# A spectral and spatial convolution pair on eight cores: the row transform cut into two halves of 128 image rows

## The chip, the cores and the metric

The kernel runs on one Trainium2 chip, on 8 cores. Each core computes one image of the batch of 8 and nothing is exchanged between cores. The metric is the device time in microseconds of the slowest core, and the figure quoted for a kernel is the median of its runs.

## What is computed

```python
def _L0_conv_ref(u, w_pos_r, w_pos_i, w_neg_r, w_neg_i):
    b, h, w, c = u.shape                       # 8, 256, 256, 64
    u_ft = jnp.fft.rfft2(u, axes=(1, 2))
    top = einsum('bxyi,ioxy->bxyo', u_ft[:, :32, :32, :], w_pos)
    bot = einsum('bxyi,ioxy->bxyo', u_ft[:, h - 32:, :32, :], w_neg)
    out_ft = zeros; out_ft[:, :32, :32] = top; out_ft[:, h - 32:, :32] = bot
    return jnp.fft.irfft2(out_ft, s=(h, w), axes=(1, 2))

x = x + _L0_conv_ref(_gn(x), ...)              # _gn: group norm, 32 groups of 2 channels, over the image
x = x + conv3x3(_gn(x), kernels)               # NHWC, 64 -> 64 channels, padding 1
```

Everything is float32. Only 64 x 32 modes of each channel carry the first layer's result.

## The kernel before

The program has three phases in time. `phase_a` (L236) takes the image through a forward transform of its rows and columns and keeps 64 x 32 modes. `phase_m` (L523) multiplies them with 64 MB of weights, which stream from HBM. `phase_b` (L770), the phase that the change touches, turns the modes back into pixels, adds the image, and applies the second norm and the 3x3 convolution. It works on 32 image pieces of 8 rows, numbered h, and on 33 blocks of outputs, numbered k.

Every engine has its own list of instructions, written out by hand, and semaphores join them. The order inside each list is thus what matters. The parts are:

- `over_kx(d)` (L894, matmuls at L904): the row transform, back over kx. The stationary operand is one pair of channels of `om` (128x128), the moving one is the table `eh` (128 x 256 image rows). Before, one group d holds CT = 4 calls of 256 columns and fills two PSUM banks. There are NT = 8 groups, and the groups take turns on the bank pairs 4-5, 6-7 and 2-3. Each float32 call appears in the profile as two matmul records and two weight loads.
- `take_t(d)`: ScalarE (L1013) and VectorE (L1129) copy the group from PSUM into `th`, each a half in two instructions of 64x512. For a group in `T_ACT` ScalarE copies both halves in four.
- `over_ky(h)` (L908, matmuls at L921): the column transform of one piece of 8 rows, 4 calls (8 records) into two banks. Before, the pieces alternate between banks 0-1 and 2-3, and a piece waits only until the pieces two before it have been added (`y_added`). The first one waits for all eight groups of `th`.
- `first_parts` and `add_pixels(h)` (VectorE, L1146 and L1139): add the image to a piece. `parts(h)` (GpSimd, L1228 to L1230) forms the sums and differences of neighbouring pixels. `high` (ScalarE, L1022 and L1026) and `low` (VectorE, L1162 and L1157) split them into two float16 parts.
- `product(k, i)` (matmuls at L949): the convolution, four parts a block, in banks 4 to 7. `plus_minus` (ScalarE, L1036), `join_sums` (VectorE, L1173) and `join_sides` (L1183) make the outputs of a block.

The scalar chain runs beside the row transform: the variance (VectorE), `norm_sum` (TensorE, L892), `frobenius` (VectorE, L1094), a root on ScalarE (L997), `scales` (VectorE, L1100 to L1114), `scaled_weights` (ScalarE, L1001), `centre` (VectorE, L1121), `high_weights` (ScalarE, L1005), and the low part of the weights (GpSimd, L1234).

VectorE's list in the fill is: `first_parts(0)`, `first_parts(1)`, `add_pixels(1)`, `low_first(0)`, `low_first(1)`, `add_pixels(2)`, `add_pixels(3)`. The change leaves it so. In a block of the loop TensorE issues two parts of the product, `over_ky(k + 4)`, and the other two parts. VectorE issues `join_sides(k - 1)`, `low(k + 1)`, `join_sums(k)`, `add_pixels(k + 4)`.

Of the kernel before, what the change touches and what calls it, by code (L numbers as in the profile page):

```python
# [769 lines left out]
def phase_b(nc, x_b, out, late_consts_in, ps, con, halves, taps, w_sq, dev0, om, oc, xc, terms, stat):  # L770
# [23 lines left out]
    CT = 4  # L794
    NT = C // 2 // CT
    T_BANKS = (4, 6, 2)
    T_ACT = (1,)
    N_TDVE = NT - len(T_ACT)
    t_bank_of = lambda d: T_BANKS[d % len(T_BANKS)]
# [3 lines left out]
    y_bank_of = lambda h: 2 * (h % 2)  # L803
    with ExitStack() as ctx:
# [34 lines left out]
        def banks_of(h):  # L839
            return ps[:, y_bank_of(h):y_bank_of(h) + 2, :].rearrange("p b (k w) -> p (b k) w", k=2)  # L840
# [10 lines left out]
        def t_views(d, a, e):  # L851

            src = ps[64 * a:64 * a + 64, t_bank_of(d):t_bank_of(d) + 2, :]
            src = src.rearrange("p b (i m e r) -> p e m r (b i)", i=2, m=NH, e=2)[:, e, :, :, :]
            c = C // 2 * a + CT * d
            return th[64 * e:64 * e + 64, :, :, c:c + CT], src

# [26 lines left out]
        def _(pe):  # L884
# [9 lines left out]
            def over_kx(d):  # L894

                if d == T_BANKS.index(2):
                    pe.wait_ge(oc_even, 1)
                    pe.wait_ge(oc_odd, 1)
                if d >= len(T_BANKS):
                    before = d - len(T_BANKS)  # L900
                    pe.wait_ge(t_act, before + 1)
                    pe.wait_ge(t_dve, before + 1 - sum(i <= before for i in T_ACT))
                for i in range(CT):
                    last = nc.tensor.matmul(ps[:, t_bank_of(d) + i // 2, i % 2 * H:(i % 2 + 1) * H],  # L904
                                            om[:, CT * d + i, :, :, :].rearrange("p a f y -> p (a f y)"), eh, start=True, stop=True)
                last.then_inc(t_done, 1)

            def over_ky(h):  # L908

                if h == 0:  # L910
                    pe.wait_ge(squares_done, 1)
                    pe.wait_ge(fro_ready, 1)
                    pe.wait_ge(t_act, NT)
                    pe.wait_ge(t_dve, N_TDVE)
                if h >= 2:

                    pe.wait_ge(y_added, h)
                for k in range(2):
                    for e in range(2):
                        mine = slice(64 * e, 64 * e + 64)  # L920
                        last = nc.tensor.matmul(ps[:, y_bank_of(h) + e, k * W:(k + 1) * W],  # L921
                                                th[mine, h, 2 * k:2 * k + 2, :].rearrange("p r c -> p (r c)"), fi[mine, :],
                                                start=True, stop=True)
                last.then_inc(y_done, 1)

            def product(k, i):
# [6 lines left out]

                if k > 0 and i == 1:
# [23 lines left out]
            for d in range(2):  # L958
                over_kx(d)
            group_sums()  # L960
            for d in range(2, 4):
                over_kx(d)
            norm_sum()
            for d in range(4, NT):
                over_kx(d)
            for h in range(LEAD):
                over_ky(h)
            for k in range(NBLK):
                for i in ORDER[:2]:
                    product(k, i)  # L970
                if k + LEAD < NH:
                    over_ky(k + LEAD)
                for i in ORDER[2:]:
# [3 lines left out]
        def _(act):  # L977
# [67 lines left out]
            root_fro()  # L1045
            take_t(3)
            take_t(4)
            scaled_weights()
            take_t(5)
            high_weights()  # L1050
            take_t(6)
            take_t(7)
            high_first(0)
            high_first(1)
            high(1)
            for k in range(NBLK):
                plus_minus(k)
                if k + 2 < NH:
                    high(k + 2)

        @block.vector
        def _(dve):
# [127 lines left out]
            variance()  # L1190
            take_t(2)
            frobenius()
            take_t(3)
            scales()
            take_t(4)
            centre()
            for d in range(5, NT):
                take_t(d)
# [69 lines left out]
```

## Time and profile before

| what | value |
|---|---|
| median of 3 runs | 528.01 us |
| the profiled execution's own time | 527.47 us |
| its span, slowest core (core 7) | 525.7 us |
| spans of the eight cores | 522.8 to 525.7 us |
| TensorE busy | 418.7 us (80%) |
| VectorE busy | 416.8 us (79%) |
| GpSimd busy | 221.6 us (42%) |
| ScalarE busy | 174.1 us (33%) |
| mean granted TensorE clock | 0.80 to 0.81 on every core |

The span is the time from the first to the last instruction on a core. The profiled execution's time is 1.8 us above its span, and 0.5 us below the median of the runs. The shares are averages over three phases with different limits; `phase_b` runs from about 267 us to the end.

### The profile page before, as it was taken

The page shows a single profiled execution, that of the slowest core. Times are in us where ns is not written, and L with a number is a line of the kernel's source. Part 1 is how long each engine was busy: PE and PEld are TensorE (multiplying, and loading weights), DVE is VectorE, ACT ScalarE, POOL GpSimd, SP SyncE. Part 2 cuts the span into 40 slices and gives each one's busy share as a digit, 9 for nine tenths or more (in the row PEclk, how much of TensorE's full clock was granted, in tenths as well). Part 3 has the DMA queues.
Part 4 walks back from the last instruction along what each step waited for, and adds up shares of the span by engine and source line. Part 5 has one row for each costly group of instructions (what it writes and reads, how often), then busy time and mean ns, then how long its engine had stood idle before and what let it go on. Part 6 is the DMA issues. An engine that isn't in the chain of part 4 may idle for free. (4 is left out here: it accounts for less than half of the span.)

```text
span 525.7 us, 5637 instructions; the slowest of 8 cores (522.8 to 525.7 us)
## 1 busy us (share of the span) xinstructions
PE 418.7 (80%) x2103; PEld 174.7 (33%) x2103; DVE 416.8 (79%) x512; ACT 174.1 (33%) x188; POOL 221.6 (42%) x103
## 2 busy tenths in 40 slices
PE   0685797566575756676687799999999999999996
PEld 0221353111211201021076344445444444545453
DVE  1687673699999886686658899877877788999995
ACT  0576612100200200020065444533543454555551
POOL 0046500000000000000001799988898888999950
PEclk9999998686776665565588588888888889999999
DMA  8999999999999999999452324433442344552223
GB/s 229 346 337 339 340 339 334 344 342 341 344 340 326 334 347 340 344 342 340 140 140 101 122 99 140 162 138 143 160 150 91 120 160 161 160 161 80 81 80 132
DMA packets 24299, 119.17 MB, mean 227 GB/s; under 512 B 3280, under 2 KB 3664, under 8 KB 11984
## 3 DMA queue, kind: packets, MB, share of 16 engines
q1 hardware_dynamic: 24272, 118.81, 66.5%
q8 instruction: 17, 0.28, 0.2%
q14 instruction: 10, 0.08, 0.1%
HBM read 101.89 MB, written 16.91 MB: 226 GB/s over the span
## 5 line engine op out<-in xcount | busy, mean ns | idle before, releaser
L1234 POOL TENSOR_TENSOR b_wl<-b_wt,b_wh 128x1024 f16<-128x1024 f32 x1 | 2.1, 2127 | 219.3 <-ACT b_wh L1005 219.3
L1162 DVE SCALAR_TENSOR_TENSOR b_zl<-b_vb,b_sc,b_zh 128x2048 f16<-128x2048 f32 x31 | 87.5, 2823 | 2.2 <-ACT b_zh L1022 2.2
L949 PE MATMUL ps<-b_zh,b_wh 128*128 128x512 f16 (+2 forms) x288 | 85.0, 387 | 3.0 <-DVE b_zl L1157 1.9
L949 PE MATMUL ps<-b_zl,b_wh 128*128 128x512 f16 (+2 forms) x288 | 84.8, 387 | 0.0
L949 PE MATMUL ps<-b_zh,b_wl 128*128 128x512 f16 (+2 forms) x288 | 84.7, 386 | 0.0
L1036 ACT ACTIVATE b_pm<-ps,stat,b_sc 128x512 f32<-128x512 f32 (+1 forms) x66 | 47.2, 766 | 110.8 <-PE ps L949 97.7
L588 PE MATMUL ps<-room,cst 128*32 128x512 f32 x256 | 47.1, 848 | 35.0 <-DVE cst L695 21.4
L1228 POOL TENSOR_TENSOR b_vb<-b_yb 128x1024 f32<-128x1024 f32 x31 | 61.6, 1987 | 25.9 <-DVE b_yb L1139 25.6
L1230 POOL TENSOR_TENSOR b_vb<-b_yb 128x512 f32<-128x512 f32 x31 | 72.5, 2338 | 0.0
L588 PE MATMUL ps<-late,cst 128*32 128x512 f32 x256 | 49.7, 886 | 26.2 <-DVE cst L695 9.8
L1022 ACT ACTIVATE b_zh<-b_vb,b_sc 128x2048 f16<-128x2048 f32 x31 | 62.0, 1999 | 12.2 <-POOL b_vb L1230 12.2
L703 DVE TENSOR_TENSOR m_picked<-ps,cst 128x512 f32<-128x512 f32 x64 | 43.4, 700 | 28.2 <-PE ps L588 27.2
L1229 POOL TENSOR_TENSOR b_vb<-b_yb 128x512 f32<-128x512 f32 x31 | 65.1, 2100 | 0.0
L706 DVE TENSOR_REDUCE om<-m_picked 128x64 f32<-128x1024 f32 x32 | 61.5, 1920 | 1.1
L1183 DVE SCALAR_TENSOR_TENSOR b_ob<-ps,b_sc,b_ob 128x1024 f32<-128x1024 f32 (+1 forms) x33 | 41.4, 1256 | 24.5 <-PE ps L949 24.1
L921 PE MATMUL ps<-cst,b_th 64*128 64x256 f32 x256 | 41.8, 453 | 4.6 <-DVE b_yb L1146 1.8
L1173 DVE SCALAR_TENSOR_TENSOR b_ob<-ps,b_sc,b_pm 128x1024 f32<-128x1024 f32 (+1 forms) x33 | 41.2, 1248 | 1.3 <-ACT b_pm L1036 1.3
L353 PE MATMUL ps<-room,cst 128*64 128x512 f32 x128 | 31.9, 631 | 12.7 <-DMA room<-x 9.6
L949 PEld LDWEIGHTS ps<-b_zh,b_wl 128*128 128x128 f16 x288 | 30.1, 105 | 33.8 <-issue 19.6
L949 PEld LDWEIGHTS ps<-b_zl,b_wh 128*128 128x128 f16 x288 | 30.1, 104 | 33.9 <-issue 19.7
L949 PEld LDWEIGHTS ps<-b_zh,b_wh 128*128 128x128 f16 x288 | 27.2, 102 | 41.3 <-issue 25.5
L510 POOL TENSOR_TENSOR late<-late 128x2048 f32<-128x2048 f32 x5 | 22.7, 4550 | 39.8 <-ACT late L397 39.8
(147 smaller groups left out, 377.6 us busy)
## 6 DMA issues: line engine op xcount, KB each, us to landing
room<-w_all SPq DMA_DIRECT2D x32, 1024.0 KB, 12.6
late<-w_all SPq DMA_DIRECT2D x32, 1024.0 KB, 12.5
room<-x SPq DMA_DIRECT2D x16, 1024.0 KB, 18.5
b_xt<-x_b SPq DMA_DIRECT2D x16, 1024.0 KB, 5.7
out<-b_ob SPq DMA_DIRECT2D x32, 512.0 KB, 3.1
cst<-constants SPq DMA_DIRECT2D x1, 680.5 KB, 7.3
kw<-kernels SPq DMA_DIRECT2D x2, 144.0 KB, 7.4
cst<-constants SPq DMA_DIRECT2D x1, 229.5 KB, 12.3
```

Source lines behind the costliest of these rows:

```text
L588: last = nc.tensor.matmul(ps[32 * tq:32 * tq + KB * NCOL, M0 + g % BANKS, :], st[:, n % 2, KB * tq:KB * (tq + 1), :].rearrange("p k n -> p ...
L703: nc.vector.tensor_tensor(picked[:, n % 2, k, :, :], ps[:, M0 + g % BANKS, :].rearrange("p (i o) -> p i o", i=KI), mask, ALU.mult).then_in ...
L706: nc.vector.tensor_reduce(om[:, :, :, 0, n], picked[:, n % 2, :, :, :].rearrange("p k i (a o) -> p o a (k i)", a=2), AX.X, ALU.add).then_i ...
L921: last = nc.tensor.matmul(ps[:, y_bank_of(h) + e, k * W:(k + 1) * W], th[mine, h, 2 * k:2 * k + 2, :].rearrange("p r c -> p (r c)"), fi[mi ...
L949: last = nc.tensor.matmul(ps[:, CV + i, at * PH:(at + len(pairs)) * PH], w[:, part, 2 * side:2 * side + 2, :].rearrange("p q o -> p (q o)" ...
L1022: nc.scalar.activation(z_slot(zh, h), v_slot(h), ACT.Copy, scale=col["rstd"]).then_inc(z_hi, 1)
L1036: last = nc.scalar.activation(pm[:, side, 0:n], ps[:, CV + 1, 0:n], ACT.Identity, scale=scale, bias=mean)
L1162: v.scalar_tensor_tensor(z_slot(zl, h), v_slot(h), col["rstd"], z_slot(zh, h), ALU.mult, ALU.subtract).then_inc(z_lo, 1)
L1183: v.scalar_tensor_tensor(both, ps[:, CV + 2:CV + 4, 0:n], col["inv_f"], both, ALU.mult, ALU.add).then_inc(out_joined, 1)
L1228: nc.gpsimd.tensor_tensor(vb[:, h % VB, :, 0:2, :], cols[:, :, :, 0:PH], cols[:, :, :, 1:1 + PH], ALU.subtract)
L1229: nc.gpsimd.tensor_tensor(vb[:, h % VB, :, 2, :], even, odd, ALU.add)
L1230: nc.gpsimd.tensor_tensor(vb[:, h % VB, :, 3, :], even, odd, ALU.subtract).then_inc(v_made, 1)
```

## The change

The row transform is cut by image rows. A group now holds CT = 8 calls of 128 columns, again two banks; groups 0 to 3 make image rows 0 to 127, groups 4 to 7 make rows 128 to 255, which only the pieces h >= 16 read. Groups 0 to 3 are issued ahead of `over_ky(0)`, groups 4 and 5 between the first column transforms, and groups 6 and 7 in blocks 2 and 5 of the loop. Groups 1, 4, 5, 6 and 7 are copied by ScalarE alone. Banks 2-3 are now kept for late groups, so all column transforms share banks 0-1 and each waits until the piece before it has been added. ScalarE's list in the head is reordered: `scaled_weights` stands before `take_t(3)`, `high_weights` after it, `take_t(4)` between `high_first(0)` and `high_first(1)`, and `take_t(5)` behind them. On VectorE, `frobenius` stands before `take_t(2)`, and `scales` and `centre` before `take_t(3)`.

```diff
-    CT = 4
-    NT = C // 2 // CT
-    T_BANKS = (4, 6, 2)
-    T_ACT = (1,)
-    N_TDVE = NT - len(T_ACT)
-    t_bank_of = lambda d: T_BANKS[d % len(T_BANKS)]
+    CT = 8
+    NTH = C // 2 // CT
+    HH = H // 2
+    T_BANKS = (4, 6, 2, 4, 6, 4, 2, 2)
+    T_ACT = (1, 4, 5, 6, 7)
+    T_AT = {2: 6, 5: 7}
+    t_before = lambda d: max((i for i in range(d) if T_BANKS[i] == T_BANKS[d]), default=None)
+    n_dve = lambda d: sum(i not in T_ACT for i in range(d + 1))
 ...
-    y_bank_of = lambda h: 2 * (h % 2)
 ...
-            return ps[:, y_bank_of(h):y_bank_of(h) + 2, :].rearrange("p b (k w) -> p (b k) w", k=2)
+            return ps[:, 0:2, :].rearrange("p b (k w) -> p (b k) w", k=2)
 ...
+            c = C // 2 * a + CT * (d % NTH)
+            m = NH // 2 * (d // NTH)
+            return th[64 * e:64 * e + 64, m:m + NH // 2, :, c:c + CT], src
 ...  (over_kx)
-                if d >= len(T_BANKS):
-                    before = d - len(T_BANKS)
-                    pe.wait_ge(t_act, before + 1)
-                    pe.wait_ge(t_dve, before + 1 - sum(i <= before for i in T_ACT))
+                if t_before(d) is not None:
+                    pe.wait_ge(t_act, t_before(d) + 1)
+                    pe.wait_ge(t_dve, n_dve(t_before(d)))
                 for i in range(CT):
-                    last = nc.tensor.matmul(ps[:, t_bank_of(d) + i // 2, i % 2 * H:(i % 2 + 1) * H],
-                                            om[:, CT * d + i, :, :, :].rearrange("p a f y -> p (a f y)"), eh, start=True, stop=True)
+                    last = nc.tensor.matmul(ps[:, T_BANKS[d] + i // 4, i % 4 * HH:(i % 4 + 1) * HH],
+                                            om[:, CT * (d % NTH) + i, :, :, :].rearrange("p a f y -> p (a f y)"),
+                                            eh[:, d // NTH * HH:(d // NTH + 1) * HH], start=True, stop=True)
 ...  (over_ky)
-                    pe.wait_ge(t_act, NT)
-                    pe.wait_ge(t_dve, N_TDVE)
-                if h >= 2:
-                    pe.wait_ge(y_added, h)
+                if h % (NH // 2) == 0:
+                    d = NTH * (h // (NH // 2) + 1) - 1
+                    pe.wait_ge(t_act, d + 1)
+                    pe.wait_ge(t_dve, n_dve(d))
+                if h >= 1:
+                    pe.wait_ge(y_added, h + 1)
 ...  (product)
+                if k == 0 and i == ORDER[0]:
+                    pe.wait_ge(t_act, T_BANKS.index(2, NTH))
 ...  (TensorE's list)
-            for d in range(2):
-                over_kx(d)
+            over_kx(0)
+            over_kx(1)
             group_sums()
-            for d in range(2, 4):
-                over_kx(d)
+            over_kx(2)
             norm_sum()
-            for d in range(4, NT):
-                over_kx(d)
-            for h in range(LEAD):
-                over_ky(h)
+            over_kx(3)
+            over_ky(0)
+            over_kx(4)
+            over_ky(1)
+            over_kx(5)
+            over_ky(2)
+            over_ky(3)
             for k in range(NBLK):
 ...
                     over_ky(k + LEAD)
+                if k in T_AT:
+                    over_kx(T_AT[k])
 ...  (ScalarE's list)
             root_fro()
+            scaled_weights()
             take_t(3)
+            high_weights()
+            high_first(0)
             take_t(4)
-            scaled_weights()
+            high_first(1)
             take_t(5)
-            high_weights()
-            take_t(6)
-            take_t(7)
-            high_first(0)
-            high_first(1)
             high(1)
 ...
                     high(k + 2)
+                if k in T_AT:
+                    take_t(T_AT[k])
 ...  (VectorE's list)
             variance()
+            frobenius()
             take_t(2)
-            frobenius()
+            scales()
+            centre()
             take_t(3)
-            scales()
-            take_t(4)
-            centre()
-            for d in range(5, NT):
-                take_t(d)
```

## Rows read from the trace of the kernel before

**Rows 1.** The page: its 40 slices, for TensorE and its granted clock.
```profile
PE   0685797566575756676687799999999999999996
PEclk9999998686776665565588588888888889999999
```

**Rows 2.** Busy time by stage, core 7: PE, PEld, DVE, ACT, POOL, then granted clock.
```profile
275.30:285.60 10.30, 8.72 (x37) 7.07 (x35) 8.90 (x24) 7.99 (x13) 2.13 (x1) 0.81 0.38 143
285.60:296.30 10.70, 5.81 (x32) 3.86 (x32) 9.20 (x12) 2.30 (x2) 3.90 (x2) 0.68 0.21 67
303.00:433.00 130.00, 130.00 (x593) 59.38 (x592) 108.58 (x70) 58.51 (x52) 114.78 (x55) 0.81 0.37 135
438.00:496.00 58.00, 58.00 (x318) 28.31 (x317) 57.90 (x37) 30.86 (x30) 56.54 (x27) 1.00 0.39 128
```

**Rows 3.** The chain that ended last, core 7: start, duration, what.
```profile
324.10 1.27 PE ps L921 x8
325.37 6.41 PE ps L949 x30
...
470.43 1.06 PE ps L921 x8
471.50 5.30 PE ps L949 x30
```

**Rows 4.** Timeline of the head, core 7: start, duration, engine, line, idle before.
```profile
275.34 8.67 PE L904 MATMUL ps<-cst,om 128*128 128x256 f32 x32
275.52 0.16 DVE L1094 TENSOR_TENSOR b_sc<-ps,w_sq 128x1 f32<-128x1 f32 x1 [0.83 <-PE ps L892]
278.96 1.15 ACT L1001 ACTIVATE b_wt<-taps,b_sc 128x1024 f32<-128x1024 f32 x1
280.15 0.71 DVE L1121 SCALAR_TENSOR_TENSOR b_wt<-cst,b_sc,b_wt 64x128 f32<-64x128 f32 x2 [0.32 <-ACT b_wt L1001]
284.05 1.40 DVE L1129 COPY b_th<-ps 64x512 f32<-64x512 f32 x2 [0.33 <-PE ps L904]
285.59 2.39 PE L921 MATMUL ps<-cst,b_th 64*128 64x256 f32 x16 [1.58 <-DVE b_th L1129]
```

**Rows 5.** TensorE records of 128x128 weights with few and many columns: windows, groups.
```profile
62.00:69.00 7.00, 6.97 (x64) 6.97 (x64) 4.76 (x7) 4.36 (x8) 1.02 (x1) 1.00 0.99 336
91.00:91.80 0.80, 0.69 (x4) 0.61 (x4) 0.02 (x2) 0.00 (x0) 0.00 (x0) 0.81 0.96 307
L311 PE MATMUL ps<-a_gh,cst 128*128 128x512 f32 x16 | 8.6, 699 | 0.0
```

**Rows 6.** Timeline of the fill, core 7.
```profile
287.03 0.69 DVE L1146 TENSOR_TENSOR b_yb<-ps,b_xt 128x512 f32<-128x512 f32 x1 [1.58 <-issue]
289.04 0.68 DVE L1146 TENSOR_TENSOR b_yb<-ps,b_xt 128x512 f32<-128x512 f32 x1
291.03 1.22 DVE L1139 TENSOR_TENSOR b_yb<-ps,b_xt 128x1024 f32<-128x1024 f32 x1
292.17 4.11 DVE L1157 SCALAR_TENSOR_TENSOR b_zl<-b_vb,b_sc,b_zh 128x1024 f16<-128x1024 f32 x2
296.20 2.34 DVE L1139 TENSOR_TENSOR b_yb<-ps,b_xt 128x1024 f32<-128x1024 f32 x2
```

**Rows 7.** Half clock: core 4's first column transforms, then core 7's first product.
```profile
284.30 3.63 PE L921 MATMUL ps<-cst,b_th 64*128 64x256 f32 x16 [1.58 <-DVE b_th L1129]
286.32 0.69 DVE L1146 TENSOR_TENSOR b_yb<-ps,b_xt 128x512 f32<-128x512 f32 x1 [2.17 <-issue]
...
284.60:288.00 3.40, 3.33 (x16) 2.42 (x14) 1.65 (x4) 0.00 (x0) 0.00 (x0) 0.50 0.00 0
...
292.00:302.00 10.00, 7.75 (x26) 3.75 (x28) 7.82 (x6) 3.62 (x4) 9.60 (x6) 0.50 0.47 154
```

**Rows 8.** Timeline of the loop late in the run, core 7.
```profile
473.37 1.21 DVE L1139 TENSOR_TENSOR b_yb<-ps,b_xt 128x1024 f32<-128x1024 f32 x1
...
476.73 1.13 PE L921 MATMUL ps<-cst,b_th 64*128 64x256 f32 x8
```

More of the change, by code:

```diff
@@ L851, in t_views @@
         def t_views(d, a, e):
[L853 to L856, printed above, removed]
+            src = ps[64 * a:64 * a + 64, T_BANKS[d]:T_BANKS[d] + 2, :]
+            src = src.rearrange("p b (i m e r) -> p e m r (b i)", i=CT // 2, m=NH // 2, e=2)[:, e, :, :, :]
+            c = C // 2 * a + CT * (d % NTH)
+            m = NH // 2 * (d // NTH)
+            return th[64 * e:64 * e + 64, m:m + NH // 2, :, c:c + CT], src
         @block.sync
@@ L920, in over_ky @@
                         mine = slice(64 * e, 64 * e + 64)
-                        last = nc.tensor.matmul(ps[:, y_bank_of(h) + e, k * W:(k + 1) * W],
+                        last = nc.tensor.matmul(ps[:, e, k * W:(k + 1) * W],
                                                 th[mine, h, 2 * k:2 * k + 2, :].rearrange("p r c -> p (r c)"), fi[mine, :],
```

## The prediction

> **What bounds the kernel now.** I read the page first. TensorE is idle part of the time in slices 20 to 22 and then busy without a gap to the last slice, and its clock line stands at 8 there, dips to 5 in slice 22, and goes to 9 near 433 us [rows 1]. The busy time by stage says the same in figures: between 303 and 433 us TensorE is busy 130.00 of 130.00 us, between 438 and 496 us 58.00 of 58.00, at a granted clock of 0.81 and 1.00. VectorE and GpSimd have room in the first stretch (108.6 and 114.8 of 130) and hardly any in the second (57.9 and 56.5 of 58) [rows 2]. The chain of waits runs through the whole loop on TensorE: 1.27 us of column transform and 6.41 us of product a block, 7.68 together, and 1.06 + 5.30 = 6.36 us at full clock [rows 3]. So from the first product on, at 296.3 us, the end is set by two things only: when the first product starts, and how much TensorE work follows it at which clock. The change moves both. A cheaper copy on ScalarE or VectorE in the loop is worth nothing.
>
> Ahead of the first product TensorE is not full. In 275.3 to 285.6 us it is busy 8.7 of 10.3 us, and in 285.6 to 296.3 us 5.8 of 10.7 [rows 2]. The second gap is the fill, a chain over VectorE. That is the free TensorE time that could take work: 1.6 + 4.9 = 6.5 us.
>
> **The cost of a group.** A group of the row transform is 8 records of 256 columns before: 32 of them take 8.67 us at clock 0.81, 0.27 each, 2.13 us a group [rows 4]. After, it is 16 records of 128 columns and 16 weight loads. The trace has no such record, so I bound it. Below: 64 records of another kind (float32 transposes) with 128x128 weights and 128 columns take 6.97 us at full clock, 0.109 each, which is 0.134 at 0.81, so a group of 16 is 2.15 us. The four records with a single column take 0.69 us at 0.81, some 0.14 each after the first's start, which is what a weight load costs when no columns hide it; 16 of these are 2.2 us [rows 5]. And records of 512 columns take 8.6 / 16 = 0.54 us [rows 5], twice the 0.27 of 256 columns: time goes with the columns and the load is hidden behind them. So 128 columns take 0.13 and the load 0.14, and whichever is longer shows: I take 0.14, 2.2 us a group, an extra of 0.1. Above: if load and columns did not overlap, 0.14 + 0.13 = 0.27 us a record and 4.3 us a group.
>
> The Trainium skill speaks against the overlap: TensorE: Matmul & The Clock Gate, Part 3 (The mechanism), says that a weight load overlaps matmuls in flight only when the row groups differ, and here both use all 128 rows. The proportion of 0.27 to 0.54 us for 256 and 512 columns does not agree with it. By the rule the sum would be that of the last rival below.
>
> **The head, up to the first column transform.** Before, it starts at 285.59 us on core 7, right behind the last copy of VectorE (284.05 + 1.40) [rows 4]. After, it needs four groups and the copies of group 3. Groups 0 to 3 end at 267.07 + 4 x 2.1 = 275.6 us, with the first three at about 273.3. The sum that counts is the scalar chain, because the copies of group 3 now stand behind it on both engines. `norm_sum` comes after three groups, so `frobenius`, at 275.52 before [rows 4], comes at 273.7. Then VectorE copies group 2 (1.40, to 275.2) while ScalarE copies its half and takes the root (to 275.35). `scales` took about 1.4 us and ends at 276.8. `scaled_weights` 1.15 us, to 278.0; `centre` 0.71 us, to 278.75; VectorE's copy of group 3 1.40 us, to 280.15 [rows 4]. First column transform at 280.3 us: 5.3 us earlier than before. All weights are ready by 282.5, well before the product, so they cost nothing; the image's loads are under way from 267 us as before and cost nothing either.
>
> **The fill, from the first column transform to the first product.** Before, this takes 296.33 - 285.59 = 10.7 us. The steps are [rows 6]: first addition at +1.44 (287.03), second at +3.45 (289.04), `add_pixels(1)` at +5.44 (291.03), the two low parts from +6.6 to +10.6, and the product starts at once, because columns 2 and 3 had only to wait for `add_pixels(1)`. After, with one pair of banks: `over_ky(1)` waits for the second addition, +4.18 (group 4 runs meanwhile and is done by +3.5), so `add_pixels(1)` starts at +5.6 instead of +5.44 and ends at +6.85. The low parts follow, +10.9; they overlap the GpSimd work as before, and ScalarE's copy of group 4 (four instructions, 2.4 us) delays the second high part to about +8.2, less than the low part would have waited for anyway. Now the new wait: `over_ky(3)` needs `y_added` of piece 2, and `add_pixels(2)` stands behind `low_first(1)` in VectorE's list, 1.17 us (half of 2.34, [rows 6]), +12.1. Then `over_ky(3)` 1.27 us, and only behind it, in TensorE's list, the product: +13.4. The fill grows from 10.7 to 13.4 us, and 2.7 of the 5.3 us are given back. Product at 293.7 us, 2.6 earlier. Group 5 lies in the wait for the low parts, free.
>
> **The clock in the head.** Core 4 shows what a longer pause does: its clock was at half behind the pause ahead of the column transforms, and the first addition came 2.02 us after the start of `over_ky(0)` (286.32 - 284.30) rather than 1.44 [rows 7]. On core 7 the clock is at half from 292 to 302 us, so 5.7 us of the first product ran at half [rows 7]. After the change TensorE pauses from 275.6 to 280.3 us, longer than any pause of the head before, and again some 3.5 us ahead of `over_ky(3)`. I expect half clock for `over_ky(0)` and group 4 (about +1 us on the chain) and again from the second pause on, for some 4 us of product instead of 5.7. That last is a gain of 1.7 x (1 - 0.5 / 0.81) = 0.65 us. Net: product at 294.7 us, 1.6 earlier, plus 0.65 from the clock: 2.3 us gained.
>
> **What is added to the loop.** Groups 6 and 7 stand on an engine without a gap: 2 x 2.2 = 4.4 us at 0.81. Nothing hides them. Their copies, 4 x 0.6 = 2.4 us each on ScalarE, lie beside it: ScalarE is busy 58.5 of 130 us there [rows 2], and TensorE does two product parts (3.2 us) and a third before it needs `plus_minus` of the next block. `product` of block 0 waits for the copy of group 5, done by about 292 us, ahead of it.
>
> **The sum.** 4.4 - 2.3 = 2.1 us late at 433 us. The loop then runs at full clock, and what was shifted behind that point shrinks by 5.30 / 6.41 = 0.83: 1.75 us. Span 525.7 + 1.75 = 527.5, own time 529.2; the median of the runs stands 0.5 above the profiled execution, so I predict 529.8 us against 528.0.
>
> **The rivals.**
> - *The half clock does not come back* (chance 0.2). The fill is denser with group 4 and 5 in it. If `over_ky(0)` and the first product both run at 0.81, the product starts 2.6 us early and the 5.7 x 0.38 = 2.2 us that half clock costs before are saved: 4.4 - 4.8 = -0.4 us, about 527.6. For it: more TensorE work between 282 and 290 us. Against it: both pauses are long.
> - *More half clock* (0.15): groups 4 and 5 and three stages of the product at half. Group 4 then ends at +5.4 rather than in the shadow, group 5 takes 3.5 us, and `over_ky(3)` 0.8 more; product at 296, no gain at all, 4.4 + 1 us: 532.5.
> - *The single pair of banks binds the loop* (0.07). `over_ky(k + 4)` now waits for `add_pixels(k + 3)`. At full clock this ends at 473.37 + 1.21 = 474.6, and the column transform starts at 476.73 [rows 8], a slack of 2.1 us, and at 0.81 nearly 4. It decides only if VectorE comes over 2.1 us late. VectorE is full there (57.9 of 58), with a cycle a little longer than TensorE's 6.36, but over ten blocks that is under 1 us. If it binds, VectorE's excess shows, about 1 us: 531.
> - *Loads do not overlap at 128 columns* (0.05), the slower side. A record is 0.27, a group 4.3 us, 2.15 more. `norm_sum` comes after three groups, 6.4 us later, and the column transform with it. Group 4 outlasts its shadow by 1.5, groups 6 and 7 add 4.3, group 5 is absorbed. 2.1 + 6.4 + 1.5 + 4.3 = 14.3, x 0.83 = 11.9 us: 540. It passes 2% from about nine tenths of a load that shows.
> - *Something else* (0.03).
>
> That the change does not do what it says is excluded by the program: groups 6 and 7 are issued in the loop.
>
> **How the numbers follow.** The forecast has 0.5. Its own range, from the bounds of clock and load, is 528 to 532. The range 525.5 to 535 takes in the first three rivals and a part of the fourth (loads that show for a third), and leaves out little over 1 in 10. About 2% is what a measurement of this kernel can tell from no change; that is 517.4 to 538.6 us. No case ends below; the fourth rival and half of the unnamed end above: faster 0.02, within 2% 0.92, slower 0.06.
>
> **What would show it.** Right: L921 starts near 280.3 us on core 7; L904 groups of 16 records take 2.1 to 2.3 us at 0.81; in the fill TensorE waits for VectorE's L1139 ahead of the last L921, and the first L949 stands right behind that at 293.5 to 296; in the loop two blocks are 2.2 us longer and the others 7.68; the chain stays on TensorE. Wrong: records of L904 apart by 0.27 us, waits of L921 for L1139 in the loop, a first product before 293, or a clock that rises at another time than 433 us.

## The result, and the profile after

The changed kernel takes 530.57 us (median of 7 runs) beside 528.01 us before (7 runs); the ratio is 1.0046 [1.0025, 1.0066]. On a second chip it was 530.86 beside 529.0, 1.0033 [1.0016, 1.005]. So it is 1.7 to 2.4 us slower, well within 2%; forecast were 529.8 us and 1.8 us slower. In some executions of either kernel the cores of a die ran at a lower clock and the time was up to 548 us; the ratios leave these out. The profiled execution's own time is 531.17 us, its span 529.4 us on core 2. Two of its cores ended at 501.3 and 505.5 us; what that is stands in the last section. Core 7, the one read before, has a span of 526.7 us (525.7 before).

The page of the changed kernel, on core 2, answers to [rows 1]:

```profile
span 529.4 us, 5767 instructions; the slowest of 8 cores (501.3 to 529.4 us)
PE   0787898457577656657587799999999999999996
PEclk9988888677776676575576688888888889999999
```

The picture is the same: a head with pauses and a low clock, then TensorE full to the end, and the clock going up in the same slice. The timeline of the changed kernel on core 7, from the row transform to the first product (columns as in [rows 4]):

```profile
266.48 4.19 PE L905 MATMUL ps<-cst,om 128*128 128x128 f32 x32 [0.36 <-PEq L546]
272.86 2.40 PE L905 MATMUL ps<-cst,om 128*128 128x128 f32 x16
276.28 1.15 ACT L1012 ACTIVATE b_wt<-taps,b_sc 128x1024 f32<-128x1024 f32 x1 [1.51 <-DVE b_sc L1125]
277.46 0.71 DVE L1132 SCALAR_TENSOR_TENSOR b_wt<-cst,b_sc,b_wt 64x128 f32<-64x128 f32 x2 [1.22 <-ACT b_wt L1012]
278.20 1.40 DVE L1140 COPY b_th<-ps 64x512 f32<-64x512 f32 x2
279.75 2.08 PE L925 MATMUL ps<-cst,b_th 64*128 64x256 f32 x8 [4.49 <-DVE b_th L1140]
281.76 3.38 PE L905 MATMUL ps<-cst,om 128*128 128x128 f32 x16
286.46 1.23 DVE L1150 TENSOR_TENSOR b_yb<-ps,b_xt 128x1024 f32<-128x1024 f32 x1 [0.45 <-PE ps L925]
287.60 4.11 DVE L1168 SCALAR_TENSOR_TENSOR b_zl<-b_vb,b_sc,b_zh 128x1024 f16<-128x1024 f32 x2
291.63 1.21 DVE L1150 TENSOR_TENSOR b_yb<-ps,b_xt 128x1024 f32<-128x1024 f32 x1
292.89 1.34 PE L925 MATMUL ps<-cst,b_th 64*128 64x256 f32 x8 [2.86 <-DVE b_yb L1150]
294.17 0.70 PE L956 MATMUL ps<-b_zh,b_wh 128*128 128x512 f16 x2
```

L905 is now the row transform, L925 the column transform, L956 the product, L1150 `add_pixels`. The row transform starts at 266.48 us. Before, it started 0.59 us later on this core:

```profile
267.07 4.16 PE L904 MATMUL ps<-cst,om 128*128 128x256 f32 x16 [0.35 <-PEq L546]
```

The change touches nothing ahead of that point, and in the trace of the kernel before the eight cores start it between 264.8 and 267.1 us, so these 0.59 us are not its doing. The first column transform starts at 279.75 us (285.59 before), with 4.49 us of pause ahead of it. The last one of the fill waits 2.86 us for `add_pixels(2)`, which stands behind the low parts (L1168), and the product follows right behind it at 294.17 us (296.33 before). So 5.8 us are won ahead of the fill, 5.25 of them by the change, and 2.2 us are left behind it, 1.6 by the change.

Busy time by stretch of the same core (columns as in [rows 2]):

```profile
275.30:279.70 4.40, 0.00 (x0) 0.00 (x0) 2.86 (x12) 3.27 (x4) 0.04 (x1) 0.66 0.48 203
279.75:288.00 8.25, 8.25 (x44) 6.88 (x45) 5.56 (x10) 3.89 (x6) 2.21 (x2) 0.64 0.00 0
294.20:298.00 3.80, 3.80 (x13) 1.51 (x12) 3.07 (x2) 3.36 (x3) 3.80 (x3) 0.53 0.13 17
300.00:432.00 132.00, 132.00 (x613) 62.77 (x611) 100.62 (x68) 60.55 (x58) 107.02 (x55) 0.81 0.36 130
436.00:496.00 60.00, 60.00 (x327) 29.25 (x326) 59.02 (x37) 30.53 (x28) 58.50 (x28) 1.00 0.40 132
```

The clock (the column ahead of the DMA share) falls in the first pause, comes back, falls again behind the second pause, and stands at 0.81 and 1.00 later, as before. The first product runs at half clock for 3.8 us where it was 5.7 [rows 7]. That is core 7. On core 2, the slowest, and on cores 5 and 6, `over_ky(3)` is at half too:

```profile
294.65 2.08 PE L925 MATMUL ps<-cst,b_th 64*128 64x256 f32 x8 [2.87 <-DVE b_yb L1150]
```

The chain of waits of core 7 (start, length, what) has this for a block of the loop, the block with group 6, and the block with group 7:

```profile
306.98 6.41 PE ps L956 x24
313.38 1.27 PE ps L925 x8
314.66 2.35 PE ps L905 x16
317.00 6.30 PE ps L956 x24
323.31 1.27 PE ps L925 x8
...
338.67 1.27 PE ps L925 x8
339.95 2.35 PE ps L905 x16
348.60 1.27 PE ps L925 x8
```

A block without a group is 6.41 + 1.27 = 7.68 us, as before. From one column transform to the next, the blocks with a group take 323.31 - 313.38 = 9.93 and 348.60 - 338.67 = 9.93 us. The group's own piece is 2.35 us, but the product behind it is 6.30 instead of 6.41, so a group adds 2.25 us.

And these are all of TensorE's waits from 275 to 520 us on that core (total, times, longest):

```profile
PE ps L925 <- DVE b_th L1140: 4.5, 1, 4.5
PE ps L925 <- DVE b_yb L1150: 2.9, 1, 2.9
```

No wait of the loop is among them. The account of core 7, stage by stage, beside what was forecast:

| stage, us | before | after | forecast change | measured change |
|---|---|---|---|---|
| start of the row transform | 267.07 | 266.48 | 0 | -0.6 |
| from there to the first column transform | 18.52 | 13.27 | -5.3 | -5.25 |
| from there to the first product | 10.74 | 14.42 | +3.7 | +3.7 |
| from there to the end of the span | 229.37 | 232.53 | +3.4 | +3.2 |

The forecast of the last row is 4.4 for the groups less 0.65 for the clock, less the 0.35 that its factor of 0.83 takes off 2.1 us. Together the three stages forecast 1.75 us and measured 1.6; with its earlier start, core 7 ended 1.0 us later than before. The last row has a piece of chance too: on this core the clock rises at 433.6 us where it rose at 435.5 before, which is worth some 2 x 0.17 = 0.3 us by the factor of 0.83.

The mean of the six cores at 0.81 in this execution is 5.0 us less, 4.2 more and 3.6 more than the mean of the eight cores before in the three stages, 2.8 us in all: on three of them the fill is about 1 us longer than on core 7, with `over_ky(3)` at half clock.

### The profile page after: what moved, and what is told of

It is laid out like the page before. It is cut to its first block and busy times, and to the rows that moved or that the text cites. A ratio compares the mean times of both kernels' runs of the same rounds, so it can differ in the third digit from the quotient of the medians.

```text
span 529.4 us, 5767 instructions; the slowest of 8 cores (501.3 to 529.4 us)
## 1 busy us (share of the span) xinstructions
PE 426.8 (81%) x2167; PEld 182.6 (34%) x2167; DVE 405.7 (77%) x504; ACT 178.7 (34%) x196; POOL 217.6 (41%) x103
## 5 line engine op out<-in xcount | busy, mean ns | idle before, releaser
L956 PE MATMUL ps<-b_zh,b_wh 128*128 128x512 f16 (+2 forms) x288 | 84.7, 386 | 1.2 <-DVE b_ob L1194 1.0
L956 PE MATMUL ps<-b_zl,b_wh 128*128 128x512 f16 (+2 forms) x288 | 84.6, 386 | 0.0
L956 PE MATMUL ps<-b_zh,b_wl 128*128 128x512 f16 (+2 forms) x288 | 84.1, 384 | 0.0
L1173 DVE SCALAR_TENSOR_TENSOR b_zl<-b_vb,b_sc,b_zh 128x2048 f16<-128x2048 f32 x31 | 81.6, 2631 | 0.0
L1236 POOL TENSOR_TENSOR b_vb<-b_yb 128x1024 f32<-128x1024 f32 x31 | 61.7, 1991 | 35.0 <-DVE b_yb L1150 34.7
L588 PE MATMUL ps<-late,cst 128*32 128x512 f32 x256 | 48.2, 861 | 28.1 <-DMA late<-w_all 10.2
L1238 POOL TENSOR_TENSOR b_vb<-b_yb 128x512 f32<-128x512 f32 x31 | 70.5, 2273 | 0.0
L1237 POOL TENSOR_TENSOR b_vb<-b_yb 128x512 f32<-128x512 f32 x31 | 63.1, 2036 | 0.0
L925 PE MATMUL ps<-cst,b_th 64*128 64x256 f32 x256 | 42.2, 454 | 7.3 <-DVE b_th L1140 4.5
L353 PE MATMUL ps<-room,cst 128*64 128x512 f32 x128 | 36.4, 712 | 9.5 <-DMA room<-x 7.0
L956 PEld LDWEIGHTS ps<-b_zl,b_wh 128*128 128x128 f16 x288 | 30.1, 104 | 33.8 <-issue 19.0
L956 PEld LDWEIGHTS ps<-b_zh,b_wl 128*128 128x128 f16 x288 | 30.0, 104 | 33.6 <-issue 19.0
L956 PEld LDWEIGHTS ps<-b_zh,b_wh 128*128 128x128 f16 x288 | 27.2, 103 | 38.9 <-issue 25.0
L1150 DVE TENSOR_TENSOR b_yb<-ps,b_xt 128x1024 f32<-128x1024 f32 x31 | 37.5, 1210 | 3.0 <-PE ps L925 3.0
```

Of the source, the lines that this page charges most:

```text
L588: last = nc.tensor.matmul(ps[32 * tq:32 * tq + KB * NCOL, M0 + g % BANKS, :], st[:, n % 2, KB * tq:KB * (tq + 1), :].rearrange("p k n -> p ...
L925: last = nc.tensor.matmul(ps[:, e, k * W:(k + 1) * W], th[mine, h, 2 * k:2 * k + 2, :].rearrange("p r c -> p (r c)"), fi[mine, :], start=T ...
L956: last = nc.tensor.matmul(ps[:, CV + i, at * PH:(at + len(pairs)) * PH], w[:, part, 2 * side:2 * side + 2, :].rearrange("p q o -> p (q o)" ...
L1173: v.scalar_tensor_tensor(z_slot(zl, h), v_slot(h), col["rstd"], z_slot(zh, h), ALU.mult, ALU.subtract).then_inc(z_lo, 1)
L1236: nc.gpsimd.tensor_tensor(vb[:, h % VB, :, 0:2, :], cols[:, :, :, 0:PH], cols[:, :, :, 1:1 + PH], ALU.subtract)
L1237: nc.gpsimd.tensor_tensor(vb[:, h % VB, :, 2, :], even, odd, ALU.add)
```

## The experiments

Each kernel ran beside the kernel before on the same chip; the number of that one is given each time, as chips differ by some us.

**The change itself, again.** No edit.

> The changed kernel itself, unedited, beside the others on the same chip. Both theories: 1.0046 of the kernel before, as first measured, 530 us on a chip where the kernel before takes 527.5 to 528.

530.86 us (12 runs) beside 529.0 (23), ratio 1.0033 [1.0016, 1.005]. The cores at clock 0.81 have a mean span of 526.95 us beside 525.50: 1.45 us. By stages, the eight cores of its trace take 5.4 us less, 3.7 more and 3.5 more than those of the kernel before in its trace, 1.8 us in all.

**The third column transform late.** The wait of 2.86 us in the fill is taken off the product's path: piece 3 moves into block 0, piece 4 to its end.

```diff
-            over_ky(3)
...
-                if k + LEAD < NH:
+                if k == 0:
+                    over_ky(3)
+                elif k + LEAD < NH:
...
+                    if k == 0:
+                        over_ky(LEAD)
```

> The changed kernel with over_ky(3) moved behind the first two product parts of block 0 (over_ky(4) to the end of that block, add_pixels(3) behind low(1)). Theory (the new wait of over_ky(3) for add_pixels(2) holds the first product for 2.9 us): the first L949-type product starts at 291.5 us instead of 294.2 on core 7, right behind the low parts; over_ky(3) then costs its 1.3 us in the loop. Net 1.4 x 0.83 = 1.2 us less than the changed kernel, about 529.2 us. Rival (GpSimd and the high parts of piece 1 would hold the second block anyway): the product starts early and TensorE waits at block 1; no change, 530.4 us.

529.86 us (14 runs) beside 527.28 (17), ratio 1.0057 [1.0027, 1.0087]: no gain over the change. The timeline of core 3 shows both halves of it:

```profile
291.39 0.63 PE L956 MATMUL ps<-b_zh,b_wh 128*128 128x512 f16 x2 [1.72 <-DVE b_zl L1171]
...
300.14 1.59 PE L925 MATMUL ps<-cst,b_th 64*128 64x256 f32 x8 [1.68 <-DVE b_yb L1153]
301.66 1.03 PE L956 MATMUL ps<-b_zh,b_wh 128*128 128x512 f16 x2
```

The product starts at 291.4 us, at 0.81 rather than at half clock. But 9 us later TensorE stands again, since piece 4 needs the banks of piece 3, whose addition comes behind a low part in VectorE's list, and behind the pause the clock is at half. What is won at the start of the product is given back one block later. The forecast of this edit (529.2 us) had the earlier product and missed this wait.

**Groups 4 and 5 in the first pause.** They need nothing but banks, and the pause ahead of `over_ky(0)` is 4.5 us.

```diff
-    T_BANKS = (4, 6, 2, 4, 6, 4, 2, 2)
+    T_BANKS = (4, 6, 2, 4, 6, 2, 2, 2)
...  (product)
-                    pe.wait_ge(t_act, T_BANKS.index(2, NTH))
+                    pe.wait_ge(t_act, 5)
...
             over_kx(3)
-            over_ky(0)
             over_kx(4)
-            over_ky(1)
             over_kx(5)
+            over_ky(0)
+            over_ky(1)
             over_ky(2)
```

> The changed kernel with groups 4 and 5 ahead of over_ky(0), in TensorE's 4.5 us pause (group 5 in banks 2-3). Theory (the pause drops the clock, and half clock lengthens over_ky(0) and group 4): the clock stays at 0.81, the first addition comes 1.44 us after over_ky(0) instead of 2.17, over_ky(1) need not wait for group 4, the first product starts 1.2 us earlier, at 293.0; but the fill is emptier and half clock reaches further into the first product, as before the change, for 0.5 us of loss: 529.6 us. Rival (the clock falls all the same, since TensorE still waits for VectorE): over_ky(0) at half clock, group 4 out of the way only, product 0.6 us earlier, no change beyond noise, 530 us.

529.37 us (7 runs) beside 527.28: no different from the change. The timeline of core 7:

```profile
273.15 6.67 PE L905 MATMUL ps<-cst,om 128*128 128x128 f32 x48
279.95 1.34 PE L925 MATMUL ps<-cst,b_th 64*128 64x256 f32 x8
284.13 1.74 PE L925 MATMUL ps<-cst,b_th 64*128 64x256 f32 x8 [2.84 <-DVE b_yb L1157]
...
292.36 2.08 PE L925 MATMUL ps<-cst,b_th 64*128 64x256 f32 x8 [3.09 <-DVE b_yb L1150]
294.38 0.93 PE L956 MATMUL ps<-b_zh,b_wh 128*128 128x512 f16 x2
```

The pause is filled and `over_ky(0)` runs at 0.81 (1.34 us, not 2.08). In return the fill is now the place with pauses, the half clock lies there, and the product starts at 294.4 us as in the changed kernel, not at 293.0 as expected. Filling one hole of the head moved the half clock to the next hole.

**All eight groups ahead of the loop.** The edit of the third column transform, and besides groups 6 and 7 in the fill, in the holes that the last run showed.

```diff
-    T_BANKS = (4, 6, 2, 4, 6, 4, 2, 2)
+    T_BANKS = (4, 6, 2, 4, 6, 2, 4, 2)
...
-    T_AT = {2: 6, 5: 7}
+    T_AT = {}
...
             over_kx(3)
+            over_kx(4)
+            over_kx(5)
             over_ky(0)
-            over_kx(4)
+            over_kx(6)
             over_ky(1)
-            over_kx(5)
             over_ky(2)
-            over_ky(3)
+            over_kx(7)
```

ScalarE's list copies groups 4 and 5 ahead of its first high parts and groups 6 and 7 behind them, and the first product waits for the copy of group 6. The kernel ran on three chips.

> All eight groups ahead of the loop: 4 and 5 in the first pause, 6 behind over_ky(0), 7 behind over_ky(2) (banks 4, 6, 2, 4, 6, 2, 4, 2); over_ky(3) behind the first two product parts, as in the run with that change alone. Theory (the free TensorE time ahead of the product is 4.5 us in the pause and 2 to 3 us in the fill, enough for all groups; the end is set by the start of the product and the work behind it): the first product starts at about 291.3 us on core 7 and nothing but over_ky(3) is added behind it: 5.0 us earlier than before, plus 1.3 us, 3.7 x 0.83 = 3.1 us less than before, 525 us, ratio 0.994. Rival (ScalarE, with 9.6 us of copies of groups 4 to 7 between 279.6 and 293 us, holds the high parts or the banks of the product): product at 293.5 or later, 527 us or more.

> The run with all groups ahead once more, on the same chip as the two runs beside it: both theories 0.995 of the kernel before, as 524.69 against 527.28 us.

> The run with all groups ahead, on the same chip as the run beside it. Both theories: 0.994 to 0.995 of the kernel before.

| chip | all groups ahead | before | ratio |
|---|---|---|---|
| first | 524.69 us (7 runs) | 527.28 us (17) | 0.995 |
| second | 528.08 us (8) | 531.56 us (23) | 0.9935 |
| third | 506.0 us (12) | 507.07 us (23) | 0.9977 [0.996, 0.9993] |

The first two ratios are those of the medians; on the second chip the executions of the kernel before spread widely (last section), so that row weighs least. It is the one version that is below both kernels each time: by 2.6 to 3.5 us where the loop runs at 0.81, and by 1.1 us on the third chip, where the clock was full. There 0.994 to 0.995 was expected and 0.9977 came, so the gain is not forecast well at full clock; the mean span of the cores at full clock fell by 2.8 us there, and why the slowest core gained less stays open. All three ratios are within 2%. The timeline of core 0 on the first chip:

```profile
271.91 6.67 PE L905 MATMUL ps<-cst,om 128*128 128x128 f32 x48
...
280.06 2.43 PE L905 MATMUL ps<-cst,om 128*128 128x128 f32 x16
...
286.91 3.68 PE L905 MATMUL ps<-cst,om 128*128 128x128 f32 x16
290.38 0.70 PE L956 MATMUL ps<-b_zh,b_wh 128*128 128x512 f16 x2
...
299.63 1.39 PE L925 MATMUL ps<-cst,b_th 64*128 64x256 f32 x8 [2.12 <-DVE b_yb L1157]
300.96 1.03 PE L956 MATMUL ps<-b_zh,b_wh 128*128 128x512 f16 x2
```

All four late groups now lie in holes of the head. A single core's start of the product is no measure, as the cores start the row transform at different times, so these are the stages again, as means of the cores at 0.81 in each trace, from the start of the row transform. The kernel before has a trace from the chip of the result alone, so this table compares over chips.

| us | kernel before (8 cores) | all groups ahead, first chip (2) | second chip (4) |
|---|---|---|---|
| to the first column transform | 18.8 | 13.4 | 13.6 |
| to the first product | 10.8 | 11.6 | 10.9 |
| to the end | 229.0 | 231.8 | 230.7 |
| sum | 258.6 | 256.8 | 255.2 |

So the product comes 4.6 to 5.1 us earlier, and 1.7 to 2.8 us of that go behind it: to `over_ky(3)`, which stands there now, and to the same wait of piece 4 (L1157 is `add_pixels` here), 2.1 us with half clock behind it on the first chip, 1.7 us without half clock on the second. The rival, that ScalarE's copies hold the product until 293.5 us or later, fell: on core 7 of the first chip it starts at 291.8 us, where 291.3 was expected. The mean span of the cores at 0.81 went from 524.40 to 521.82 us on the first chip, 2.6 less, and from 528.92 to 526.62 on the second, 2.3 less.

**The groups in the loop, nearly taken out.** Only one call of eight is issued in groups 6 and 7, so part of the row transform is left out. (A version without these two groups and their copies at all gave no result.)

```diff
-                for i in range(CT):
+                for i in range(CT if d not in T_AT.values() else 1):
```

> The changed kernel with groups 6 and 7 cut to one of their eight calls each (seven eighths of the transform of rows 128 to 255 for half of the channels is left out); copies and waits stay. Theory (TensorE alone sets the loop, the copies cost nothing): 2 x 14 of the 32 records in blocks 2 and 5 go, 2 x 2.05 = 4.1 us at clock 0.81, times 0.83 behind the rise of the clock, 3.4 us less than the changed kernel: ratio 0.9935 to it, 0.998 to the kernel before. Rival (the copies on ScalarE or the single pair of banks carry part of the price): less than 2.5 us.

528.57 us (13 runs) beside 529.0, and beside 530.86 for the whole change: 2.3 us less. The chain of core 3:

```profile
314.76 0.48 PE ps L905 x2
...
338.18 0.48 PE ps L905 x2
```

The pieces shrink from 2.35 to 0.48 us, 1.87 each, and 2 x 1.87 x 0.83 = 3.1 us is what the chain loses. The medians show 2.3, and so do the mean spans of the cores at 0.81 (526.95 and 524.65 us). That is below the 2.5 us under which the rival was to hold, that ScalarE's copies or the single pair of banks carry a part of the price. The traces speak for the theory. From the first product to the end, the cores at 0.81 take 232.5 us in the repeat of the change (mean of 8) and 229.0 with one call (mean of 6): 3.5 us less. On the two of them whose half clock lies as in the repeat it is 3.2 us, the 3.1 of the chain. What is missing lies ahead of the product, where the edit changes nothing: from the start of the row transform to the first product these cores take 28.4 us instead of 27.9, and they start it 0.15 us later. So the loop's two groups carry the loss of the change, on TensorE. With one call the product behind the group is 6.30 us again, so the difference is the records' own: (2.35 - 0.48) / 14 = 0.134 us each, which is 128 columns at 0.81.

**One column transform less in hand.** If the wait for the banks is the trouble, the columns may simply run three pieces ahead instead of four; `over_ky(3)` and `add_pixels(3)` then leave the head.

```diff
-    LEAD = 4
+    LEAD = 3
```

> The changed kernel with LEAD = 3: over_ky(k + 3) in block k, so over_ky(3) stands in block 0 and no column transform stands at the end of that block (that is where the run with the third column late lost 2.3 us and a stretch of half clock). Theory: the first product starts at 291.5 us on core 3 or 7 as in that run, TensorE has no pause behind it, and the clock stays at 0.81 behind it: 2.7 us earlier start, 1.3 us of over_ky(3) moved behind it, and the 1.3 us that the changed kernel loses to half clock in its first product saved: 2.7 x 0.83 = 2.2 us less than the changed kernel, about 528 us. Rival (with one piece less in hand VectorE or GpSimd holds TensorE in the loop at full clock, where both are full): 530 us or more, with waits of over_ky or product for VectorE after 433 us.

537.45 us (5 runs) beside 529.0, ratio 1.0168 [1.0147, 1.0188]. The waits of core 5 behind 433 us, and the chain of that core summed by line:

```profile
ACT b_zh L1032 <- POOL b_vb L1236: 44.6, 13, 4.4
...
PE ps L956 <- DVE b_zl L1172: 5.3, 6, 1.5
```

```profile
by line: POOL b_vb L1236 15.0%; POOL b_vb L1234 10.8%; POOL b_vb L1235 10.0%; issue 6.9%; PE ps L956 1.1%; PE ps L905 0.7%; PE ps L925 0.6%; DVE b_zl L1172 0.4%; ACT b_zh L1032 0.4%; POOLq L805 0.4%; DVE b_ob L1193 0.3%; DVE b_th L1139 0.3%
```

TensorE has left the chain: GpSimd's sums and differences of pixels (L1234 to L1236) are its longest parts. The shares reach back over the whole loop, but up to 433 us TensorE has no wait in it on this core; its waits for low parts come at full clock. The four pieces in hand are what covers GpSimd at full clock, where it is busy 58.5 of 60 us in the window above. From the first product to the end the cores take 241.2 us (mean of 8) where the change took 232.5; these waits are 5.3 of the 8.7, and `over_ky(3)`, which moved behind the start of the product, some 1.1.

**All groups ahead and three in hand.** The edit that puts all eight groups ahead, with LEAD = 3 in place of its moved column transform.

> All eight groups ahead of the loop as in the run with all groups ahead, with LEAD = 3 instead of the single moved column. Theory: the 2.1 us wait of the second column transform of block 0 and the half clock behind it go (3.4 us at half instead of 0.81 is 1.3 us): 3.4 x 0.83 = 2.8 us less than that run's 524.7 us, about 522 us, ratio to the kernel before 0.989. Rival (one piece less in hand binds the full-clock part of the loop): 524.5 us or more.

532.18 us (7 runs) beside 529.0, ratio 1.0056 [1.0034, 1.0078]. It is 5.3 us better than three in hand alone, about what the groups ahead are worth beside the change, and still slower than before: the expected 522 us left out the full-clock part, where TensorE again waits for low parts (4.6 us behind 434 us on core 5).

**Three in hand at first, the fourth caught up in block 4.** To keep the cover of GpSimd and lose the wait, once with all groups ahead and once with the change as it is.

```diff
+    CATCH = 4
+    lag = lambda k: LEAD - (k <= CATCH)
...
-                    over_ky(k + LEAD)
+                    over_ky(k + lag(k))
...
+                    if k == CATCH:
+                        over_ky(k + LEAD)
```

`over_ky(3)` leaves the head in both, and VectorE's list adds the pieces in the same order, that of piece 8 behind `join_sides(4)`.

> All eight groups ahead of the loop, over_ky(3) in block 0 and one column transform a block (piece k + 3) up to block 4, where over_ky(8) is issued too, at its end, and from there on piece k + 4 as before. Theory (in the run with LEAD = 3 the loop lost its time only in the full-clock part, where the chain of additions, GpSimd and high and low parts has a piece less in hand; at 0.81 that chain has 7.68 us a block for 6.4 us of work and can catch up): no wait of a product after 433 us, first product at 290.5 us, no pause of TensorE in blocks 0 and 1. Against the run with all groups ahead it saves the 2.1 us wait and 1.3 us of half clock: 3.4 x 0.83 = 2.8 us less, ratio to the kernel before 0.989 to 0.990. Rival (the pieces never get ahead again, GpSimd being the slow link also at 0.81): products wait after 433 us as with LEAD = 3, ratio 1.00 or above.

> The changed kernel (groups 6 and 7 in the loop) with the same order of column transforms: piece k + 3 up to block 4, caught up there. Theory (the wait of over_ky(3) for add_pixels(2) costs the changed kernel 2.7 us at the start of the product, of which over_ky(3) itself takes 1.3 back, and about 1.3 us of half clock): 2.7 x 0.83 = 2.2 us less than the changed kernel, ratio to the kernel before 0.999 to 1.000 where the changed kernel has 1.0033. Rival (half clock falls on the loop's start anyway): 1.1 us less, 1.001.

530.01 us (13 runs) with all groups ahead and 535.84 us (12 runs, ratio 1.0063 [1.0017, 1.011]) with the change, beside 531.56. The executions of the kernel before spread from 510.57 to 549.64 us on that chip, and the first isn't told from it by its median. By cores it is two things: those at 0.81 have a mean span of 527.1 us beside 528.9, those at full clock 514.3 beside 507.5. Its ratio of 1.0148 [1.0077, 1.022] rests on the two executions of each kernel in which every core was at full clock. The edit had brought a wait of its own, here on core 3 of the first of the two (290 to 433 us):

```profile
DVE b_ob L1191 <- DMA out<-b_ob: 7.5, 2, 4.8
```

The output buffer was not free: SP's list has the loads of the image ahead of the stores, and the loads still ran four pieces ahead and waited there. So neither run prices the wait for the banks.

**The same with the loads in step.** SP's list follows the catch-up too (`load_next` by `lag(k)`), on the chip whose clock was full.

```diff
-            for m in range(LEAD // PER):
+            for m in range((LEAD - 1) // PER):
...
-                if (k + LEAD + 1) % PER == 0:
-                    load_next((k + LEAD + 1) // PER - 1)
+                if (k + lag(k) + 1) % PER == 0:
+                    load_next((k + lag(k) + 1) // PER - 1)
```

> The run with groups ahead and catch-up, with the image loads in SP's list moved to where the pieces are now added (there the load of a later piece stood ahead of a store and waited for an addition, and the first join of blocks 3 and 5 waited 4.8 and 2.7 us for that store). Theory: no join waits for a store, TensorE has no pause from block 0 on where the clock is 0.81, ratio to the kernel before 0.990 on cores that run the loop at 0.81. Rival (with a piece less in hand in blocks 0 to 4 VectorE's and GpSimd's chain binds there all the same, above all on cores at full clock): no better than the run with all groups ahead, 0.994 or above.

509.28 us (12 runs) beside 507.07, ratio 1.0041 [1.0023, 1.0059], and beside 506.0 for all groups ahead alone. TensorE's waits from 285 to 508 us on core 6:

```profile
PE ps L927 <- DVE b_yb L1157: 4.8, 2, 3.4
PE ps L958 <- DVE b_zl L1180: 3.5, 3, 2.2
```

The store's wait is gone, but the wait for the banks is not (4.8 us beside 4.2 us without the catch-up, one of the two in the fill each time), and TensorE now waits 3.5 us for low parts too, where it was 0.2. At full clock the catch-up only adds. At 0.81, where the engines beside TensorE have more room, the corrected order wasn't tried.

## Why the prediction came out as it did

- **Bound.** That the start of the first product and the work of TensorE behind it set the end: borne out by the chain, and by the run with one call, which takes back the loss by taking work from two blocks.
- **Head.** Forecast 280.3 us for the first column transform, measured 279.75. The order of the steps was as worked out. The 0.55 us are the earlier start of the row transform on this core; counted from there, the head was to take 13.2 us and took 13.27.
- **Fill.** Forecast 13.4 us, and 1 more for half clock in it: 14.4. Measured 279.75 to 294.17, 14.4. The single pair of banks and VectorE's list make it, by the wait for `add_pixels(2)`.
- **Clock.** On core 7, half clock for `over_ky(0)` (2.08 us) and in group 4 (3.38), and for 3.8 us of the product where 4 were forecast. The rival that it doesn't come back fell. The rival that there is more of it held in part on cores 2, 5 and 6, where `over_ky(3)` ran at half and the fill took 15.4 to 15.6 us; the slowest core of this execution is one of them. The forecast was worked out for core 7, and that the median of the slowest cores came so near it is partly luck.
- **The rise of the clock.** Taken as 433 us from the slices of the page. By core it lies between 433.1 and 435.7 us in the kernel before and between 433.6 and 435.2 in the changed one, so this moves a single core's span by up to some 0.4 us.
- **Price of a group.** Forecast 2.2 us; it adds 2.25. Its piece in the loop, 2.35 us, is just outside the 2.1 to 2.3 given as its sign, but 0.1 of it comes back in the product behind. In a row a record costs 6.67 / 48 = 0.139 us, as taken; at the margin 0.134. The rival of 0.27 us a record fell: 16 records would have been 4.3 us. The Trainium skill's page TensorE: Matmul & The Clock Gate, Part 3 (The mechanism), says that weight loads overlap matmuls in flight only when their row groups differ. The trace doesn't agree: all these loads use all 128 rows, and a record comes each 0.139 us where 0.27 would be needed without overlap.
- **Single pair of banks in the loop.** No wait from the first product to 520 us on core 7, so this rival fell for the change. Its mechanism came up in block 0 as soon as the fill was made shorter, 1.2 to 2.9 us by run and core, and in both edits that gained nothing over the change TensorE stands waiting for an addition. No run gives the column transforms their second pair of banks back, so what the pair costs by itself isn't measured; nor is the new order of ScalarE's and VectorE's lists told apart from the split.
- **Sum.** Forecast 1.75 us of span; the three stages of core 7 make 1.6, the mean of the cores on the second chip 1.45, the two ratios 1.7 and 2.4. Counted from the start of the row transform, no stage was off by more than 0.3 us on core 7.

What the prediction had not weighed is the alternative: 6.5 us of free TensorE time ahead of the product were named in it, and groups 6 and 7, 4.5 us, fit in such holes. Issued there, the split is a gain of 1.1 to 3.5 us by chip instead of a loss of 2.

## What to carry to other kernels

A piece of work that is taken from a head with holes and put into a loop whose bounding engine has none costs its whole duration (2.25 us for a group that took 2.2 in a row); the head gives back only what its next wait allows. Before work is moved out of a head, the holes nearer to it should be filled first, and the wait that each one hides named, since a hole that is filled shows the next one, often with the low clock behind it. How many pieces an engine has in hand can be cover for another engine that is nearly full: measure it ahead of reducing it.

## What the runs showed of the hardware

The clock limit of the loop is shared by pairs of cores, and it isn't always there. The cores of the changed kernel's profiled execution:

```profile
core 0: 501.3 us, clock 0.843
core 1: 505.5 us, clock 0.839
core 2: 529.4 us, clock 0.793
core 3: 527.7 us, clock 0.793
```

Core 0 has a granted clock of 1.00 from 294.7 us to the end, core 2 of 0.81 until 435 us. Pairs (0-1, 2-3, 4-5, 6-7) free of the limit were seen with most versions, and a pair had it or was free of it together; with the kernel before, cores were free of it in 72 of 136 cases on the chip of 527.28 us, in 12 of 184 on that of 529.0, and in all 184 on the one of 507.07 us. As the slowest core counts, the time falls only when all four pairs are free, which happened once with groups 4 and 5 in the first pause (506.92 us), twice with the kernel before on the chip of 531.56 us (510.57 and 512.13), and on the chip of 507.07 in all executions but one, of whichever kernel. What decides it isn't known. A comparison over chips would have shown 4% between equal kernels; beside the kernel before on the same chip it shows the 0.5% that is there.

Half clock came behind pauses in these heads: behind the 4.5 us pause of the change and, on seven of the eight cores of its repeat, behind the 2.9 us pause; behind pauses of 2.8 and 3.1 us in the fill with groups 4 and 5 ahead; behind the 2.1 us wait of block 0 with all groups ahead. `over_ky(0)` ran at 0.81 where no pause stood ahead of it. But a pause doesn't always bring it: on cores 1 and 2 of the run with one call the same pause of 2.9 us was followed by 0.81, and so were the waits of 1.7 us on the second chip with all groups ahead. What decides isn't settled here.
